# A graph network on one core: source blocks copied to a ring at fixed addresses in the last edge stage

## The edit

ScalarE copies the source blocks of the even groups, GpSimd those of the odd ones, into a ring of eight groups (`near_tab`, in memory that the stage does not use otherwise); this is done in the turns of the loop alone. TensorE then reads them at fixed addresses, waits on a semaphore per slot, and loads only the eight destinations of a pair. Two matmuls of zeros, 512 columns each, are added to `acc` at each even group of the stage, ahead of the register loads.

```diff
@@ -47,6 +47,9 @@
 K1 = PIECES * F + 1
 MULTI = 2 * UN * GT
 TURNS = IT + 2
+FIRST = 2 + IT % 2
+NEAR = (5,)
+BUSY = {5: (2, 0)}
 NC = PER // CK
 SG = NC * 2
 RECW = REC + 2 * HID
@@ -178,6 +181,7 @@
         er32 = sb("er", [P, UN, GT, REC // 2], fp32)
         er = er32[:].rearrange("p u q c -> p (u q c)").bitcast(bf16).rearrange("p (u q c) -> p u q c", u=UN, q=GT)
         prow = rowbuf[:].rearrange("p (r e) -> p r e", r=UN)
+        near_tab = rowbuf[:, 0:RING * GT * PIECES * F].rearrange("p (r q f) -> p r q f", r=RING, q=GT)
         rrow = rowbuf[:].bitcast(i16).rearrange("p (r e) -> p r e", r=UN)
         gathers = early[:, 0:RING * 2 * GE].rearrange("p (s k e) -> p s k e", s=RING, k=2)
         ohd = sb("ohd", [P, RING, GT, P], bf16)
@@ -273,6 +277,7 @@
 
         s_er = [sem(f"s_er{k}") for k in range(UN)]
         s_gathers = [sem(f"s_gathers{k}") for k in range(RING)]
+        s_near = [sem(f"s_near{k}") for k in range(RING)]
         s_ohd = [sem(f"s_ohd{k}") for k in range(RING)]
         s_calls = sem("s_calls")
         s_mask = sem("s_mask")
@@ -317,7 +322,7 @@
 
         def turns(eng, step, lag=LAG):
 
-            first = 2 + IT % 2
+            first = FIRST
             for i in range(first):
                 for u in range(UN):
                     step(Turn(i // 2, i % 2), u)
@@ -344,6 +349,14 @@
         def uses(ph, t):
 
             return (IT // 2 + (IT % 2 if t.par == 0 else 0)) * BY_DST[ph] + t.half
+
+        def from_near(ph, t):
+
+            return ph in NEAR and not isinstance(t.i, int)
+
+        def near_uses(ph, t):
+
+            return (IT - FIRST) // 2 * NEAR.index(ph) + t.half - (FIRST - t.par + 1) // 2
 
         def bank_no(ph, t, u, b):
@@ -603,6 +616,23 @@
                 pool.indirect_dma_start(Rr[0:BN, a * F:a * F + F], None, rows_d,
                                         bass.IndirectOffsetOnAxis(dstn_i[0:BN, a:a + 1], 0)).then_inc(s_yrows, 16)
 
+            def near_copy(t, u):
+
+                if u % 2 != 1 or not behind(t, u, 0) or not from_near(5, t):
+                    return
+                n = group_no(5, t, u)
+                at = nc.values_load_multi_w_load_instructions(
+                    calls[0:1, bass.ds(t.i, 1), u // 2, GT * 1:GT * 1 + GT].rearrange("a i k -> a (i k)"),
+                    engines=[mybir.EngineType.Pool], min_val=0, max_val=NB * PIECES * F,
+                    skip_runtime_bounds_check_because="blocks are numbered below that")[1]
+                pool.wait_ge(s_tx, n - RING + 1)
+                for q in range(GT):
+                    last = pool.tensor_copy(near_tab[:, slot(t, u), q, :], T48[:, bass.ds(at[q], PIECES * F)])
+                last.then_inc(s_near[slot(t, u)], 1)
+
+            pool.wait_ge(s_tabready, 6)
+            turns(pool, near_copy)
+
         @block.scalar
         def _(act):
             act.wait_ge(s_cst, 32)
@@ -740,6 +770,23 @@
                 rows_step(i)
             sqrt(4, st3[:], st2[:])
             sqrt(5, rdeg[:], cnt[:])
+            def near_copy(t, u):
+
+                if u % 2 != 0 or not behind(t, u, 0) or not from_near(5, t):
+                    return
+                n = group_no(5, t, u)
+                at = nc.values_load_multi_w_load_instructions(
+                    calls[0:1, bass.ds(t.i, 1), u // 2, GT * 0:GT * 0 + GT].rearrange("a i k -> a (i k)"),
+                    engines=[mybir.EngineType.Activation], min_val=0, max_val=NB * PIECES * F,
+                    skip_runtime_bounds_check_because="blocks are numbered below that")[1]
+                act.wait_ge(s_tx, n - RING + 1)
+                for q in range(GT):
+                    last = nc.scalar.activation(near_tab[:, slot(t, u), q, :], T48[:, bass.ds(at[q], PIECES * F)],
+                                                ACT.Copy)
+                last.then_inc(s_near[slot(t, u)], 1)
+
+            act.wait_ge(s_tabready, 6)
+            turns(act, near_copy)
             sqrt(6, st3[:], st2[:])
 
         @block.vector
@@ -1298,6 +1345,8 @@
 
                 def tables_of(a, b):
 
+                    if from_near(ph, t):
+                        return [near_tab[:, s, q, F * c:F * c + F] for q in range(a, b) for c in range(PIECES)]
                     return addresses([T48[:, bass.ds(source[q] + F * c, F)]
                                       for q in range(a, b) for c in range(PIECES)])
@@ -1306,6 +1355,8 @@
                     pe.wait_ge(s_er[u], loads_done(0, t.i))
                 else:
                     pe.wait_ge(s_gathers[s], 16 * (uses(ph, t) + 1))
+                if from_near(ph, t):
+                    pe.wait_ge(s_near[s], near_uses(ph, t) + 1)
                 if positive(n):
                     pe.wait_ge(s_txc, n)
                 if ph == 0:
@@ -1325,7 +1376,11 @@
 
                 s, h = slot(t, u), half_no(5, t, u)
                 k = PIECES * F
-                tables = addresses([T48[:, bass.ds(source[q], k)] for q in range(GT)])
+                if from_near(5, t):
+                    tables = [near_tab[:, s, q, :] for q in range(GT)]
+                    pe.wait_ge(s_near[s], near_uses(5, t) + 1)
+                else:
+                    tables = addresses([T48[:, bass.ds(source[q], k)] for q in range(GT)])
                 pe.wait_ge(s_gathers[s], 16 * (uses(5, t) + 1))
                 if u % 2 == 0:
                     pe.wait_ge(s_mask, h - 3)
@@ -1416,15 +1471,22 @@
                         last = add(sums[q], oh4[:, u, q, P * j:P * j + P], mrow[:, u, q, j, 0:K1])
                 last.then_inc(s_scat, 1)
 
+            def zero_sums(ph, u):
+
+                for _ in range(BUSY.get(ph, (0, 0))[u % 2]):
+                    add(acc[:, 0:BANK], zeros[:, 0:P], zeros[:, 0:BANK])
+
             def run(ph, wide):
 
                 regs = [None]
 
                 def step(t, u):
+                    zero_sums(ph, u)
+                    skip = 2 * GT if from_near(ph, t) else 0
                     if u % 2 == 0:
                         regs[0] = nc.values_load_multi_w_load_instructions(
-                            calls[0:1, bass.ds(t.i, 1), u // 2, :].rearrange("a i k -> a (i k)"), engines=[mybir.EngineType.PE],
-                            min_val=0, max_val=home(NB),
+                            calls[0:1, bass.ds(t.i, 1), u // 2, skip:].rearrange("a i k -> a (i k)"),
+                            engines=[mybir.EngineType.PE], min_val=0, max_val=home(NB),
                             skip_runtime_bounds_check_because="blocks are numbered below that")[1]
                     k = GT * (u % 2)
                     if behind(t, u, 0) and ph == 5:
@@ -1435,7 +1497,7 @@
                     if ph < 3 and before:
                         linear(ph, *before)
                     if behind(t, u, LAG):
-                        k = 2 * GT + GT * (u % 2)
+                        k = 2 * GT - skip + GT * (u % 2)
                         scatter(ph, *behind(t, u, LAG), wide, regs[0][k:k + GT])
 
                 turns(pe, step)
@@ -1445,6 +1507,7 @@
                 regs = [None]
 
                 def step(t, u):
+                    zero_sums(4, u)
                     if u % 2 == 0:
                         regs[0] = nc.values_load_multi_w_load_instructions(
                             last_calls[0:1, bass.ds(t.i, 1), u // 2, :].rearrange("a i k -> a (i k)"),
```

## The computation

```python
def _L3_gnn_ref(features, src, dst):
    out_deg = jnp.clip(jnp.zeros(n).at[src].add(ones), 1.0, None)
    in_deg = jnp.clip(jnp.zeros(n).at[dst].add(ones), 1.0, None)
    x = features * (out_deg ** (-0.5))[:, None]
    agg = jnp.zeros_like(features).at[dst].add(x[src])
    return agg * (in_deg ** (-0.5))[:, None]
...
x = _layernorm(x + _L3_gnn_ref(x, src, dst), axis=-1)
```

## The kernel as it stood

| what | value |
|---|---|
| time, median of 3 | 4139.37 us |
| profiled execution, its time | 4135.46 us |
| its span | 4133.4 us |
| TensorE matmuls, busy | 2772.6 us (67%) |
| VectorE, busy | 2706.2 us (65%) |
| ScalarE, busy | 1821.7 us (44%) |
| GpSimd, busy | 2799.2 us (68%) |
| granted TensorE clock, mean | 0.643 of full |

### Its profile

How to read it: one execution, slowest core, us unless ns; L and a number is a source line. 1 busy time by engine, 2 the same in 40 slices (tenths; PEclk the granted TensorE clock), 3 DMA queues, 4 the chain that set the end, 5 groups by cost and what they waited for, 6 DMA issues and landing times.

```text
span 4133.4 us, 104869 instructions
## 1 busy us (share of the span) xinstructions
PE 2772.6 (67%) x25649; PEld 2120.1 (51%) x25657; DVE 2706.2 (65%) x4587; ACT 1821.7 (44%) x4421; POOL 2799.2 (68%) x2446
## 2 busy tenths in 40 slices
PE   0788888888617777776777767777444441676554
PEld 0566666666515555554555545555333331665443
DVE  9433333333229999997888868888678883887554
ACT  2334333433207777765666656666222220444000
POOL 0577777777608888878999979999799994000000
PEclk9999999999855555555555555555555555555555
DMA  4233333333357777765555445555799992333564
GB/s 125 92 131 131 132 132 131 131 132 132 112 27 210 213 211 209 206 190 149 160 160 161 143 142 161 159 161 151 230 320 321 322 320 54 91 87 88 174 195 138
DMA packets 749901, 675.01 MB, mean 163 GB/s; under 512 B 285662, under 2 KB 645851, under 8 KB 749820
## 3 DMA queue, kind: packets, MB, share of 16 engines
q1 hardware_dynamic: 711500, 550.56, 46.6%
q0 software_dynamic: 38320, 123.48, 8.3%
HBM read 459.87 MB, written 213.70 MB: 163 GB/s over the span
## 4 chain that ended last, share of the span: by engine, by line
POOL 46%; issue 31%; DVE 10%; PE 8%; SPq 1%; POOLq 1%; DMA 1%; ACT 1%; DVEq 1%; ACTq 0%
POOL work L558 29%; POOL rec_d L579 16%; PE acc L1376 4%; DVE work L1084 2%; SPq L446 1%; DVE key L830 1%; PE TX L1347 1%; DVE H L980 1%; DVE early L1070 1%; DVE work L1007 1%; POOL Rr L603 1%; PE W L1334 1%; DVE dplace L831 1%; POOLq L590 1%; PE H L1347 1%
## 5 line engine op out<-in xcount | busy, mean ns | idle before, releaser
L558 POOL TENSOR_TENSOR work<-work,xg 128x512 f32<-128x512 f32 x1632 | 2018.1, 1352 | 289.5 <-ACT work L657 262.2
L980 DVE TENSOR_REDUCE H<-work 128x64 f32<-128x1024 f32 x816 | 999.8, 1225 | 269.7 <-POOL work L558 256.3
L579 POOL DMA_INDIRECT rec_d<-work,pos_i x782 | 750.4, 960 | 371.4 <-issue 237.7
L1376 PE MATMUL acc<-work,ohd 128*128 128x147 bf16 x4080 | 693.8, 325 | 138.0 <-DVE work L1022 121.3
L1320 PE MATMUL TX<-T,early 128*128 x9792 | 490.8, 177 | 429.4 <-ACT xg L698 225.0
L1320 PEld LDWEIGHTS TX<-T,early 128*128 128x128 bf16 x9792 | 407.4, 108 | 597.8 <-ACT xg L698 280.9
L657 ACT ACTIVATE work<-W 128x512 f32<-128x512 f32 x1224 | 666.7, 603 | 37.5 <-PE W L1369 24.2
L1369 PE MATMUL W<-wstack,early 99*128 99x256 bf16 x2448 | 617.2, 407 | 3.1 <-ACT work L657 2.9
L1376 PEld LDWEIGHTS acc<-work,ohd 128*128 128x128 bf16 x4080 | 469.5, 140 | 256.6 <-issue 186.2
L676 ACT ACTIVATE work<-acc 128x384 bf16<-128x384 f32 x408 | 213.9, 524 | 497.3 <-DVE acc L995 497.3
L1255 PE MATMUL acc<-w2s,early 128*128 128x256 f32 x1568 | 379.8, 385 | 10.6 <-DVE work L867 4.1
(11 more groups left out here) (231 smaller groups left out, 3147.8 us busy)
## 6 DMA issues: line engine op xcount, KB each, us to landing
early<-gathers_d SPq DMA_DIRECT2D x408, 256.0 KB, 2.7
ohd<-ohd_d SPq DMA_DIRECT2D x816, 128.0 KB, 2.5
work<-rec_d SPq DMA_DIRECT2D x204, 512.0 KB, 4.7
gathers_d<-early SPq DMA_DIRECT2D x204, 256.0 KB, 3.8
early<-gathers_d SPq DMA_DIRECT2D x408, 128.0 KB, 2.8
rowbuf<-place_d SPq DMA_DIRECT2D x204, 128.0 KB, 3.8
ohd_d<-ohd SPq DMA_DIRECT2D x204, 128.0 KB, 3.6
rowbuf<-dplace_d SPq DMA_DIRECT2D x204, 128.0 KB, 3.1
```

The lines of the kernel that those rows point to most:

```text
L558: return eng.tensor_tensor(w, w, xi, ALU.mult)
L579: pool.indirect_dma_start(rec_d, bass.IndirectOffsetOnAxis(pos_i[0:m, k:k + 1], 0), rec32[0:m, r, k % CK, :], None).then_inc(s_sc[r], 16)
L980: V.tensor_reduce(msg[:, u, :, :], wr[:, u, :, :].rearrange("p q (o i) -> p q o i", o=F), AX, ALU.add)\
L1376: return T.matmul(out, one_hots, x, start=False, stop=False, skip_group_check=True)
```

## A guess before measuring

TensorE was taken to set the sixth stage's pace, 2.68 us a pair; 96 pairs would save 65 us at full clock or 20 us at half clock, weighed to 4077 us, range 4053 to 4122 us.

## Measured

The edit hardly moved the run time (-0.38%).

| | before | after |
|---|---|---|
| time, median | 4139.72 us (6 runs) | 4123.40 us (6 runs) |
| span of the profiled execution | 4133.4 us | 4116.9 us |
| granted TensorE clock, mean | 0.643 | 0.669 |

The change makes the kernel 16.3 us faster: the ratio is 0.9962, 95% interval 0.9951 to 0.9972. That is a quarter of what was forecast (62 us), and just outside the range.

A forecast was written before the change was run, and what follows sets the result against it.

The forecast's parts named there:

- the forecast's list of limits: Sixth stage at full clock, per pair: array 1.3 us, sequencer 1.7, VectorE 1.36, DMA 1.77, ScalarE under 1.5, GpSimd no longer.
- TensorE's sequencer set the pace before: Sixth stage: a pair took 2.68 us; the array worked 1.60 us, then idled 0.99 us behind its sequencer loading 16 registers.
- Half of the register loads shrink the 0.99 us gap ahead of a pair's matmuls to about 0.5 us: Sixth stage, TensorE: taking half of the loads leaves a gap of about 0.5 us.
- The array gets over 90% busy and that raises the clock: Sixth stage: zero matmuls fill the gap, the array is over 90% busy, and full clock is expected for most of it.
- The clock decides between 20 and 65 us of gain: Sixth stage, 96 pairs: 0.68 us less each at full clock, 65 us; 0.2 us less at half clock, 20 us.
- The half-clock case: Sixth stage with the clock still at half: a pair costs 1.6 + 0.9 = 2.5 us, 0.2 us less, 20 us in all.
- Once the clock is up, a pair takes 2.0 us, set by the sequencer, VectorE or the transfers (1.36 to 1.77 us): Sixth stage at full clock: array work falls to 1.3 us, other limits come, and the pair takes about 2.0 us.
- The copies hold nobody up: Sixth stage: ScalarE's four copies, about 217 ns each, and its loads take under 1.5 us; GpSimd's are expected no longer.
- The other side, 4160 us at an unchanged clock, with zero matmuls that the loads do not hide: Sixth stage at half clock, zero matmuls not hidden: a pair takes 2.9 us, time about 4160 us; slower overall given 0.06.

## Afterwards

### Why the prediction was wrong

The main cause of the measured outcome is a limit that the forecast's list of limits left out: SyncE, which issues the transfers of the one-hot matrices, needs 10.01 us for the 16 issues of a loop iteration. TensorE took 10.78 us before, so shortening its work could bring no more than 0.77 us in each of 24 iterations, 18.5 us, and once some 2.6 us at the loop's start from matrices loaded ahead, however much shorter it became. With SyncE issuing half as often and the same bytes moved, the changed kernel took 4073.5 us instead of 4123.4 us.

- **TensorE's sequencer set the pace before: right.** Halving SyncE's issues on the kernel before left it at a ratio of 0.9999 (0.9990 to 1.0009), and a faster array (zero matmuls alone, clock 0.84) at 1.0001. With SyncE's issues halved, it was the copies and the halved loads that took a pair from 2.67 us to 1.9 us.
- **Half of the register loads shrink the 0.99 us gap ahead of a pair's matmuls to about 0.5 us: right in kind, too small in size.** With SyncE issuing half as often and no zero matmuls the gap was 0.22 us at the slower clock, and the pair 1.90 us.
- **The array gets over 90% busy and that raises the clock: the rise came, the busy share did not.** The array's busy share went from 60% to 76%, and the granted clock from 0.50 to 0.91, so from the 1.2 GHz level to mostly the 2.4 GHz one. This agrees with the Trainium skill, "TensorE: Matmul & The Clock Gate", Part 1, that activity releases the half clock.
- **The clock decides between 20 and 65 us of gain: wrong.** Without the zero matmuls the changed kernel ran at a clock of 0.51 in the stage and took 4121.1 us, the same time. With SyncE issuing half as often it took 4073.5 us with them and 4071.8 us without, and in the latter a pair took 1.90 us at the slower clock and 1.91 us at the faster. On the kernel before they raised the clock to 0.84 and moved nothing (ratio 1.0001). The half-clock case, 2.5 us a pair, was 1.6 us of array work and 0.9 us of zero matmuls on top, and its sum was off as well: the two zero matmuls had taken 1.06 us in the trace of before, which makes 2.7 us and no gain.
- **Once the clock is up, a pair takes 2.0 us, set by the sequencer, VectorE or the transfers (1.36 to 1.77 us): this step failed.** The list held SyncE nowhere. Its four issues a pair, 0.60 us apart in the mean, and the loop's jump make 2.50 us. Measured was 2.47 us, and 1.93 us with half the issues: the forecast of 2.0 us was good for a kernel without that limit, though its 1.7 us for TensorE's sequencer was a guess that no row stood behind. With half the issues a pair took 1.73 to 1.79 us inside an iteration and 2.47 us across the jump. The limit stood in the trace of before: SyncE's issues came some 0.6 us apart, and it waited for TensorE only 14.7 us out of 200.
- **The copies hold nobody up: right.** ScalarE took 230 ns a copy and GpSimd 223 ns; even with all copies on ScalarE it was busy half the time and the iteration stayed 10.01 us.
- **A term nobody had in the sum: about 7 us given back in the first section.** GpSimd's 782 scatters there slowed from a median of 960 to 969 ns and from 987.4 to 994.7 us in all, in a stage that the diff doesn't touch. With GpSimd's copy loop taken out, and ScalarE doing all copies, they took 987.6 us again, at 4115.2 us for the kernel. So the added code on GpSimd causes it; by what mechanism was not tried.
- **The other side, 4160 us at an unchanged clock, with zero matmuls that the loads do not hide: did not come.** The clock rose, and the zero matmuls added to the kernel before left a pair at 2.67 us, so there they run within the gap.

In the profiled executions the sum is then: the loop of the sixth stage 255.9 to 234.8 us, 21.1 us less; the opening of the first edge stage 6.5 us later (1228.4 to 1234.9 us); 1.9 us less in what lies between and behind; together 16.5 us of span.

### What to carry to other kernels

Before you price the removal of a wait, read how long the engine behind it in the ring, here the one that issues the transfers, waits for the engine that you speed up: that slack (0.8 us an iteration) is the most that can come for long, apart from what the ring already holds at the start. Count issues as work: 0.60 us each was the floor while the DMA engines were busy 71% of the time, and loading two groups with one issue brought three times as much as the change, on top of it; without the change it brought nothing. The Trainium skill, "DMA: Bandwidth & Descriptors", section "Issuing engines are not separate DMA queues", says that the sequencer's time to start a DMA is usually small relative to the DMA; here an issue took 0.60 us against 2.2 us from issue to landing, and was the limit all the same, as the transfers overlap and the issues do not. A raised clock brought nothing in any of these kernels, as the array then idled longer instead.

### What was not expected of the hardware

- Code added to GpSimd's program for the sixth stage made its indirect scatters in the first section 9 to 12 ns slower each (960 to 969 or 972 ns at the median), in all four profiled kernels that had it, and in none of the four without.
- One issue for two groups (256 KB) kept SyncE 0.37 us, against 0.33 us for one of 128 KB, and the next issue could still follow 0.63 us later: the cost is nearly all per issue.
- Two matmuls of zeros a pair lifted the granted clock at an unchanged time of the pair: from 0.50 to 0.84 in the kernel before, from 0.51 to 0.91 in the changed one, and from 0.61 to 1.00 with SyncE's issues halved.
